# Fp16 halves of the masked exponentials: split before the turn or behind it, in the first propagate stage of a four-layer graph network

## The chip, the cores and the metric

One core of one Trainium2 chip runs the whole program in one launch. The metric is the device time of that launch in microseconds (us); lower is better. The engines are TensorE (PE, its weight loads PEld), VectorE (DVE), ScalarE (ACT), GpSimd (POOL) and SyncE (SP, which issues DMAs). Each works through its own instructions in the order in which the program gives them, and semaphores tie the engines together.

## What is computed

The reference is a stack of four graph layers on `x` (2048 x 512) with an adjacency matrix `adj` (2048 x 2048). The change lies in layer 0, which runs this twice (s = 0, 1):

```
A  = softmax of Q W2 K^T, of which each row keeps its largest entries
     until their probabilities reach 0.9, and is normalised again
R  = (adj + I) / its row sums
Xf = R @ Xf
Xa = A @ Xa
Z += Xf @ U1[s] + Xa @ U2[s]
```

The first of the two runs (s = 0) is the first propagate stage. There Xf and Xa are the same matrix.

## The kernel before

Products that need fp32 accuracy are made of fp16 halves: a value is its fp16 rounding ("high") plus the fp16 rounding of the rest ("low"), and `product` (L164 to L172) multiplies high by high, high by low, and low by high, three matmuls of 128 x 512 for each block of 128 rows of the contraction, accumulated in one PSUM bank.

`stage_select` (L903) is the propagate stage. It takes the 2048 rows in 16 tiles of 128 (index t), two tiles at a time (pair p, t = 2p, p = 0 to 7). For one tile it does the following.

- **logits** (`logits_of`, L1035): 8 matmuls into `ps_l`, a PSUM tile of 128 x 2048 fp32 in four banks.
- **peak** (VectorE, L1297): row maxima and moments of the logits; **exponential** (ScalarE, L1136): `e` = exp(logits), 128 x 2048 fp32 in SBUF, four tiles deep.
- **guess** (GpSimd), **probe**, **newton**, **leave_room**, **cut_below**, **gather_top**, **settle** (VectorE): they find each row's threshold. **cut_e** (L1469, instruction L1472) multiplies `e` by the mask.
- **turn_e** (L1046, instructions L1055): 16 fp32 transposes of 128 x 128 bring the masked `e` into `ps_l`, which the logits no longer need. **e_split** (ScalarE, L1129, instruction L1133): four casts of 128 x 512 from PSUM make the high half `et[..., 0, ...]`. **low_e** (VectorE, L1480, instruction L1485): four subtractions of 128 x 512, PSUM minus high half, make the low half.
- **attend** (L1058): 48 matmuls, A @ Xa, from `et`.
- **rows** (L1067, in two halves): 2 + 24 and 24 matmuls, R @ Xf, from `panel`, the fp16 halves of a turned adjacency panel. ScalarE makes the high half (**panel_split**, L1150), VectorE the low half (**low_panel**, L1497). The low half needs the high half.
- **take** (ScalarE, L1161: L1172 scales a finished PSUM bank into SBUF and so frees it, L1178 makes its high half), **low_out** (VectorE, L1490), **finish** (TensorE L180: 8 fp16 transposes; ScalarE L1184: copy out of PSUM, L1186: a DMA that ScalarE issues). "r" is the R side, "a" the A side.

The order on every engine is written out by hand, and it is skewed: while pair p is being sorted, pair p - 1 is turned and multiplied. TensorE's order in pair p, with t = 2p, is turn_e(t-2), rows(t, first half), finish a(t-3), finish r(t-1), turn_e(t-1), rows(t, second half), logits(t+2), attend(t-2), logits(t+3), attend(t-1), finish r(t), rows(t+1), finish a(t-2). Three waits matter here. The first half of rows(t) waits until ScalarE has taken the bank of rows(t-1), `wait(pe, out_read["r"], t)`. On ScalarE, `take("r", t-1)` stands behind the four casts of e_split(t-2), and those stand behind finish a of the pair before. On VectorE, low_e(t-1) stands behind low_panel(t+1):

```
                    if p:
                        low_out("r", t - 1)
                        low_e(t - 2)
                    newton(p, 0)
                    low_panel(t + 1)
                    if probes > 1:
                        probe(p)
                    if p:
                        low_e(t - 1)
```

In the first stage `probes` is 1. After the last pair a tail turns and multiplies tiles 14 and 15. The second stage (s = 1) is the same function without panel_split, low_panel and sum_row (the row sums of `adj`, L1158), with more work on VectorE.

Of the kernel before, what the change touches and what calls it, by code (L numbers as in the profile page):

```python
# [6 lines left out]
P = 128  # L7
N = 2048
# [43 lines left out]
def wait(eng, sem, value):  # L52

    if not isinstance(value, int) or value > 0:
        eng.wait_ge(sem, value)
# [847 lines left out]
def stage_select(nc, m, s):  # L903
# [9 lines left out]
    with ExitStack() as ctx:  # L913
# [8 lines left out]
            row_sum = sb("row_sum", [P, 2, 2])  # L922
        e = sb("e", [P, 4, N])
        et = sb("et", [P, 2, 2, T, P], F16)
        below = sb("below", [P, 2, N])
        unused = sb("unused", [P, N], F16)
        cand = sb("cand", [P, 2, segs, 8])
# [13 lines left out]
        split = {"r": sb("r_split", [P, 2, 2, D], F16), "a": sb("a_split", [P, 2, 2, D], F16)}  # L941
        turned = {"r": sb("r_turned", [P, 2, 8 * P], F16), "a": sb("a_turned", [P, 2, 8 * P], F16)}
        ps_l = m.ps("p_logits", [P, N], F32, ctx)
        ps_t = m.ps("p_turn", [P, 2, 8 * P], F16, ctx)
        ps = {"r": m.ps("p_out_r", [P, D], F32, ctx), "a": m.ps("p_out_a", [P, D], F32, ctx)}

# [6 lines left out]
        logits, max_done, e_made = sem("logits"), sem("max_done"), sem("e_made")  # L953
        cut, turned_e, e_high, e_low, kept_inv = sem("cut"), sem("turned_e"), sem("e_high"), sem("e_low"), sem("kept_inv")
        turn_ready, turn_read = sem("turn_ready"), sem("turn_read")
        moment, guessing, guessed = sem("moment"), sem("guessing"), sem("guessed")
        out_ready = {k: sem(f"{k}_ready") for k in "ra"}
        out_read = {k: sem(f"{k}_read") for k in "ra"}
# [24 lines left out]
        with nc.Block() as block:  # L983
# [50 lines left out]
            def _(pe):  # L1034
# [10 lines left out]

                def turn_e(t):  # L1046

                    pe.wait_ge(cut, t + 1)
                    pe.wait_ge(e_made, min(T, (t & ~1) + 4))
                    for c in range(4):  # L1050
                        if t % 2:
                            pe.wait_ge(e_low, 4 * (t - 1) + c + 1)
                        for j in range(4):
                            k = 4 * c + j
                            last = pe.transpose(ps_l[:, k * P:(k + 1) * P], e[:, t % 4, k * P:(k + 1) * P], m.ident32[:, :])  # L1055
                        last.then_inc(turned_e, 1)

                def attend(t):  # L1058
                    b = t % 2
                    wait(pe, out_read["a"], t)  # L1060
                    for c in range(4):
                        pe.wait_ge(e_low, 4 * t + c + 1)
                        pairs = [((et[:, b, 0, j], et[:, b, 1, j]), (xa[:, j, 0], xa[:, j, 1])) for j in range(4 * c, 4 * c + 4)]
                        last = product(pe, ps["a"][:, :], pairs, start=c == 0, stop=c == 3)
                    last.then_inc(out_ready["a"], 1)
# [27 lines left out]
                pe.wait_ge(x_loaded, 32 if first else 64)  # L1093
                for p in range(G):
                    t = 2 * p
                    if p:
                        turn_e(t - 2)
                    rows(t, 0)
                    if p > 1:
                        finish("a", t - 3)  # L1100
                    if p:
                        finish("r", t - 1)
                        turn_e(t - 1)
                    rows(t, 1)
                    if p and p < G - 1:
                        logits_of(t + 2)
                    if p:
                        attend(t - 2)
                    if p and p < G - 1:
                        logits_of(t + 3)  # L1110
                    if p:
                        attend(t - 1)
                    finish("r", t)
                    rows(t + 1, 0)
                    rows(t + 1, 1)
                    if p:
                        finish("a", t - 2)
# [8 lines left out]

            @block.scalar
            def _(act):
                def e_split(t, c):  # L1129
                    act.wait_ge(turned_e, 4 * t + c + 1)  # L1130
                    if c == 0:
                        wait(act, out_ready["a"], t - 1)
                    act.copy(et[:, t % 2, 0, 4 * c:4 * c + 4].rearrange("p j n -> p (j n)"),  # L1133
                             ps_l[:, 512 * c:512 * c + 512]).then_inc(e_high, 1)
# [60 lines left out]
                for p in range(G):  # L1195
                    t = 2 * p
                    if p:
                        for c in range(4):
                            e_split(t - 2, c)
                        take("r", t - 1)  # L1200
                    panel_split(t + 1)
                    if p > 1:
                        finish("a", t - 3)
# [19 lines left out]
                    finish("r", t)  # L1223
                    if p:
                        finish("a", t - 2)
                for c in range(4):
                    e_split(T - 2, c)
                take("r", T - 1)
# [67 lines left out]
            def _(dve):  # L1296
# [182 lines left out]

                def low_e(t):  # L1480
                    b = t % 2
                    for c in range(4):
                        dve.wait_ge(e_high, 4 * t + c + 1)
                        part = slice(4 * c, 4 * c + 4)
                        dve.tensor_tensor(et[:, b, 1, part].rearrange("p j n -> p (j n)"), ps_l[:, 512 * c:512 * c + 512],  # L1485
                                          et[:, b, 0, part].rearrange("p j n -> p (j n)"), ALU.subtract).then_inc(e_low, 1)
# [1551 lines left out]
```

## Time and profile before

| | us |
|---|---|
| median of 3 runs | 2055.71 (2055.59 to 2060.0) |
| the profiled execution | 2052.99 |
| its span, first to last instruction | 2050.9 |
| TensorE busy in the span | 1473.4 (72%) |
| VectorE busy | 1394.3 (68%) |
| ScalarE busy | 503.3 (25%) |
| GpSimd busy | 320.1 (16%) |

The span is one execution; the 2.1 us around it belong to the launch. Busy time is summed over stages with different limits, so the shares say little about one stage: in the first propagate stage, about 130 to 612 us in the span, both TensorE and VectorE are near nine tenths busy. TensorE's granted clock has two levels, 1.2 and 2.4 GHz; a granted clock of 1.00 is the upper one throughout, 0.50 the lower one.

### The profile page before, as it was taken

What the parts mean: (1) busy time and instruction counts of PE and PEld (TensorE: products, weight loads), DVE (VectorE), ACT (ScalarE), POOL (GpSimd) and SP (SyncE); (2) the same over time, 40 slices, a digit from 0 to 9 for tenths busy, and PEclk for the clock granted to TensorE, in tenths of its full rate; (3) what the DMA queues carried; (4) which work ended last, traced back from release to release, by engine and by line L of the source; (5) the groups of instructions that cost most, each with busy time, mean ns of one, the idle gap of its engine ahead of it and who ended that gap; (6) DMA issues with size and microseconds to landing.
All of it is one profiled execution on the core that took longest, in us unless ns stands there. A gap on an engine that the chain in (4) does not pass through costs nothing. (4 is left out here: it accounts for less than half of the span.)

```text
span 2050.9 us, 23212 instructions
## 1 busy us (share of the span) xinstructions
PE 1473.4 (72%) x7280; PEld 713.8 (35%) x7280; DVE 1394.3 (68%) x3770; ACT 503.3 (25%) x725; POOL 320.1 (16%) x575
## 2 busy tenths in 40 slices
PE   1256999999985457876967876188888289993354
PEld 1122444444442123433433343033334134441122
DVE  2138988888822799999999996256666325554796
ACT  3333344443321111222212212211111212221121
POOL 2212111111100301001101100012121111111552
PEclk9987999999997688898998988689999699997676
DMA  4654444443114410010111100355545344441552
GB/s 131 208 199 160 153 161 165 155 148 139 62 57 149 164 46 31 32 62 31 37 57 36 36 33 21 124 221 185 185 184 190 131 178 159 147 153 46 176 156 95
DMA packets 89348, 246.26 MB, mean 120 GB/s; under 512 B 10240, under 2 KB 10240, under 8 KB 76928
## 3 DMA queue, kind: packets, MB, share of 16 engines
q1 hardware_dynamic: 60032, 185.45, 25.6%
q10 hardware_dynamic: 25344, 46.28, 6.1%
q0 software_dynamic: 3840, 12.98, 2.1%
q8 instruction: 57, 0.93, 0.2%
q14 instruction: 75, 0.61, 0.1%
HBM read 169.05 MB, written 75.63 MB: 119 GB/s over the span
## 5 line engine op out<-in xcount | busy, mean ns | idle before, releaser
L169 PE MATMUL p_out_r<-p_xf,p_panel 128*128 128x512 f16 x512 | 200.2, 391 | 0.0
L170 PE MATMUL p_out_r<-p_xf,p_panel 128*128 128x512 f16 x512 | 199.3, 389 | 0.0
L171 PE MATMUL p_out_r<-p_xf,p_panel 128*128 128x512 f16 x512 | 198.8, 388 | 0.0
L1055 PE MATMUL p_logits<-ident,p_e 128*128 128x128 f32 x512 | 77.0, 315 | 101.6 <-DVE p_e L1472 101.6
L1139 ACT ACTIVATE p_e<-p_logits,p_table 128x2048 f32<-128x2048 f32 x32 | 62.9, 1967 | 266.9 <-DVE p_table L1305 266.9
L1253 POOL TENSOR_SCALAR p_table<-p_table 128x2 f32<-128x2 f32 x16 | 3.6, 228 | 763.5 <-ACT p_e L1139 763.5
L1404 DVE MAX8 p_cand<-p_below 128x8 f32<-128x64 f32 (+1 forms) x768 | 117.5, 232 | 2.8
L169 PE MATMUL l_o<-l_sup,l_panel 128*128 128x512 f16 x256 | 97.7, 382 | 29.6 <-DMA l_x<-x 29.6
L1322 DVE SCALAR_TENSOR_TENSOR p_unused<-p_e,p_table 128x2048 f16<-128x2048 f32 x48 | 112.7, 2348 | 8.3 <-POOL p_table L970 5.8
L1042 PE MATMUL p_logits<-k_high,qw 128*128 128x512 f16 x128 | 59.6, 465 | 78.3 <-ACT p_e L1139 65.4
L1055 PEld LDWEIGHTS p_logits<-ident,p_e 128*128 128x128 f32 x512 | 69.8, 166 | 103.8 <-DVE p_e L1472 103.8
L1133 ACT CAST p_et<-p_logits 128x512 f16<-128x512 f32 x128 | 68.4, 595 | 145.0 <-PE p_logits L1055 144.8
L169 PE MATMUL p_out_a<-p_xa,p_et 128*128 128x512 f16 x256 | 99.0, 387 | 1.6 <-ACT p_a L1172 1.6
L170 PE MATMUL p_out_a<-p_xa,p_et 128*128 128x512 f16 x256 | 98.4, 384 | 0.0
L169 PE MATMUL p_out_a<-p_xf,p_et 128*128 128x512 f16 x256 | 97.0, 379 | 1.6 <-ACT p_a L1172 1.6
L171 PE MATMUL p_out_a<-p_xa,p_et 128*128 128x512 f16 x256 | 98.1, 383 | 0.0
L1485 DVE TENSOR_TENSOR p_et<-p_logits,p_et 128x512 f16<-128x512 f32 x128 | 79.4, 681 | 27.5 <-ACT p_et L1133 27.5
L169 PE MATMUL o_y<-o_u,o_parts 128*128 128x512 f16 x256 | 97.8, 382 | 0.0
L170 PE MATMUL o_y<-o_u,o_parts 128*128 128x512 f16 x256 | 97.8, 382 | 0.0
L170 PE MATMUL l_o<-l_sup,l_panel 128*128 128x512 f16 x256 | 97.6, 381 | 0.0
L171 PE MATMUL o_y<-o_u,o_parts 128*128 128x512 f16 x256 | 97.6, 381 | 0.0
L171 PE MATMUL l_o<-l_sup,l_panel 128*128 128x512 f16 x256 | 97.5, 381 | 0.0
(318 smaller groups left out, 3234.2 us busy)
## 6 DMA issues: line engine op xcount, KB each, us to landing
p_raw_panel<-in_adj_panels SPq DMA_DIRECT2D x16, 1024.0 KB, 7.7
p_adj_row<-in_adj SPq DMA_DIRECT2D x16, 1024.0 KB, 8.2
panels<-p_panel SPq DMA_DIRECT2D x16, 1024.0 KB, 4.9
p_panel<-panels SPq DMA_DIRECT2D x16, 1024.0 KB, 5.1
o_parts<-turned SPq DMA_DIRECT2D x16, 1024.0 KB, 5.8
o_adj_row<-in_adj SPq DMA_DIRECT2D x16, 1024.0 KB, 8.2
l_panel<-panels SPq DMA_DIRECT2D x16, 1024.0 KB, 5.6
q_xt<-turned SPq DMA_DIRECT2D x2, 4096.0 KB, 14.0
```

Of the source, the lines that this page charges most:

```text
L169: pe.matmul(out, ah, bh, start=start and i == 0, stop=False)
L170: pe.matmul(out, ah, bl, start=False, stop=False)
L171: last = pe.matmul(out, al, bh, start=False, stop=stop and i == n - 1)
L1042: pe.matmul(ps_l[:, cols], q, m.k_high[:, cols], start=True, stop=False)
L1055: last = pe.transpose(ps_l[:, k * P:(k + 1) * P], e[:, t % 4, k * P:(k + 1) * P], m.ident32[:, :])
L1133: act.copy(et[:, t % 2, 0, 4 * c:4 * c + 4].rearrange("p j n -> p (j n)"), ps_l[:, 512 * c:512 * c + 512]).then_inc(e_high, 1)
L1139: act.activation(e[:, t % 4], ps_l[:, :], ACT.Exp, bias=val["neg_max"][:, par, b:b + 1], scale=L, accum_out=val["total"][:, par, b:b + 1]) ...
L1253: pool.tensor_scalar(v["goal"], v["total"], P_TOP, None, ALU.mult)
L1322: dve.scalar_tensor_tensor(out=unused[:, :], in0=e[:, (2 * p + b) % 4], scalar=val["t"][:, par, b:b + 1], in1=e[:, (2 * p + b) % 4], op0=A ...
L1404: dve.max(cand[:, b, g], below[:, b, g * width:(g + 1) * width])
L1485: dve.tensor_tensor(et[:, b, 1, part].rearrange("p j n -> p (j n)"), ps_l[:, 512 * c:512 * c + 512], et[:, b, 0, part].rearrange("p j n -> ...
```

## The change

In the first stage alone, the masked `e` (128 x 2048 fp32 in SBUF) is split before it is turned. ScalarE casts it to a new SBUF tile `halves` (one cast of 128 x 2048, `e_halves`), VectorE subtracts (one subtraction of 128 x 2048, in low_e's place), and TensorE turns both halves with 32 fp16 transposes into `ps_l`, read as fp16. ScalarE then copies the four banks to `et` bit by bit, two fp16 in an fp32 word; VectorE no longer reads PSUM for it. `turn_e` now waits for the low half, and turn_e(t-2) moves behind the first half of rows(t). On ScalarE, `take("r", t-1)` moves ahead of e_split(t-2), between the two casts of e_halves, and the second cast, for t-1, comes there too.

```diff
--- before.py
+++ after.py
@@ -922,6 +922,8 @@
             row_sum = sb("row_sum", [P, 2, 2])
         e = sb("e", [P, 4, N])
         et = sb("et", [P, 2, 2, T, P], F16)
+        if first:
+            halves = sb("halves", [P, 2, 2, N], F16)
         below = sb("below", [P, 2, N])
         unused = sb("unused", [P, N], F16)
         cand = sb("cand", [P, 2, segs, 8])
@@ -941,6 +943,7 @@
         split = {"r": sb("r_split", [P, 2, 2, D], F16), "a": sb("a_split", [P, 2, 2, D], F16)}
         turned = {"r": sb("r_turned", [P, 2, 8 * P], F16), "a": sb("a_turned", [P, 2, 8 * P], F16)}
         ps_l = m.ps("p_logits", [P, N], F32, ctx)
+        ps_h = ps_l[:, :].bitcast(F16)
         ps_t = m.ps("p_turn", [P, 2, 8 * P], F16, ctx)
         ps = {"r": m.ps("p_out_r", [P, D], F32, ctx), "a": m.ps("p_out_a", [P, D], F32, ctx)}
 
@@ -953,6 +956,7 @@
         logits, max_done, e_made = sem("logits"), sem("max_done"), sem("e_made")
         cut, turned_e, e_high, e_low, kept_inv = sem("cut"), sem("turned_e"), sem("e_high"), sem("e_low"), sem("kept_inv")
         turn_ready, turn_read = sem("turn_ready"), sem("turn_read")
+        half_high, half_low = sem("half_high"), sem("half_low")
         moment, guessing, guessed = sem("moment"), sem("guessing"), sem("guessed")
         out_ready = {k: sem(f"{k}_ready") for k in "ra"}
         out_read = {k: sem(f"{k}_read") for k in "ra"}
@@ -1045,6 +1049,18 @@
 
                 def turn_e(t):
 
+                    if first:
+                        pe.wait_ge(half_low, t + 1)
+                        pe.wait_ge(e_made, min(T, (t & ~1) + 4))
+                        for n, c in enumerate((0, 2, 1, 3)):
+                            if t % 2:
+                                pe.wait_ge(e_low, 4 * (t - 1) + n + 1)
+                            for j in range(8):
+                                k = 8 * (c % 2) + j
+                                last = pe.transpose(ps_h[:, (8 * c + j) * P:(8 * c + j + 1) * P],
+                                                    halves[:, t % 2, c // 2, k * P:(k + 1) * P], m.ident[:, :])
+                            last.then_inc(turned_e, 1)
+                        return
                     pe.wait_ge(cut, t + 1)
                     pe.wait_ge(e_made, min(T, (t & ~1) + 4))
                     for c in range(4):
@@ -1059,7 +1075,7 @@
                     b = t % 2
                     wait(pe, out_read["a"], t)
                     for c in range(4):
-                        pe.wait_ge(e_low, 4 * t + c + 1)
+                        pe.wait_ge(e_low, 4 * t + (2 * (c // 2) + 2 if first else c + 1))
                         pairs = [((et[:, b, 0, j], et[:, b, 1, j]), (xa[:, j, 0], xa[:, j, 1])) for j in range(4 * c, 4 * c + 4)]
                         last = product(pe, ps["a"][:, :], pairs, start=c == 0, stop=c == 3)
                     last.then_inc(out_ready["a"], 1)
@@ -1093,9 +1109,11 @@
                 pe.wait_ge(x_loaded, 32 if first else 64)
                 for p in range(G):
                     t = 2 * p
-                    if p:
+                    if p and not first:
                         turn_e(t - 2)
                     rows(t, 0)
+                    if p and first:
+                        turn_e(t - 2)
                     if p > 1:
                         finish("a", t - 3)
                     if p:
@@ -1126,7 +1144,23 @@
 
             @block.scalar
             def _(act):
+                def e_halves(t):
+                    if not first:
+                        return
+                    act.wait_ge(cut, t + 1)
+                    wait(act, turned_e, 4 * (t - 1))
+                    act.copy(halves[:, t % 2, 0], e[:, t % 4]).then_inc(half_high, 1)
+
                 def e_split(t, c):
+                    if first:
+                        c = (0, 2, 1, 3)[c]
+                        n = (0, 2, 1, 3).index(c)
+                        act.wait_ge(turned_e, 4 * t + n + 1)
+                        if n == 0:
+                            wait(act, out_ready["a"], t - 1)
+                        act.copy(et[:, t % 2, c // 2, 8 * (c % 2):8 * (c % 2) + 8].rearrange("p j n -> p (j n)").bitcast(F32),
+                                 ps_l[:, 512 * c:512 * c + 512]).then_inc(e_low, 1)
+                        return
                     act.wait_ge(turned_e, 4 * t + c + 1)
                     if c == 0:
                         wait(act, out_ready["a"], t - 1)
@@ -1195,9 +1229,14 @@
                 for p in range(G):
                     t = 2 * p
                     if p:
+                        e_halves(t - 2)
+                        if first:
+                            take("r", t - 1)
+                            e_halves(t - 1)
                         for c in range(4):
                             e_split(t - 2, c)
-                        take("r", t - 1)
+                        if not first:
+                            take("r", t - 1)
                     panel_split(t + 1)
                     if p > 1:
                         finish("a", t - 3)
@@ -1223,6 +1262,8 @@
                     finish("r", t)
                     if p:
                         finish("a", t - 2)
+                e_halves(T - 2)
+                e_halves(T - 1)
                 for c in range(4):
                     e_split(T - 2, c)
                 take("r", T - 1)
@@ -1479,6 +1520,11 @@
 
                 def low_e(t):
                     b = t % 2
+                    if first:
+                        dve.wait_ge(half_high, t + 1)
+                        wait(dve, turned_e, 4 * (t - 1))
+                        dve.tensor_tensor(halves[:, b, 1], e[:, t % 4], halves[:, b, 0], ALU.subtract).then_inc(half_low, 1)
+                        return
                     for c in range(4):
                         dve.wait_ge(e_high, 4 * t + c + 1)
                         part = slice(4 * c, 4 * c + 4)
```

ScalarE at the start of a pair in the steady part of the stage (p_halves is the new SBUF tile of the halves, p_et the turned halves, p_logits the PSUM tile). Before:

```order
L1184 COPY p_a_turned<-p_turn 128x512
L1186 DMA turned<-p_a_turned 128x1024
L1133 CAST p_et<-p_logits 128x512 x4
L1172 ACTIVATE p_r_50<-p_out_r,inv_row 128x512
L1178 CAST p_r_split<-p_r_50 128x512
L1150 CAST p_panel<-p_raw_panel 128x2048
L1184 COPY p_a_turned<-p_turn 128x512
L1186 DMA turned<-p_a_turned 128x1024
L1184 COPY p_r_turned<-p_turn 128x512
L1186 DMA turned<-p_r_turned 128x1024
L1133 CAST p_et<-p_logits 128x512 x4
```

The same place of the changed kernel:

```order
L1218 COPY p_a_turned<-p_turn 128x512
L1220 DMA turned<-p_a_turned 128x1024
L1152 CAST p_halves<-p_e 128x2048
L1206 ACTIVATE p_r_51<-p_out_r,inv_row 128x512
L1212 CAST p_r_split<-p_r_51 128x512
L1152 CAST p_halves<-p_e 128x2048
L1161 COPY p_et<-p_logits 128x512 x4
L1184 CAST p_panel<-p_raw_panel 128x2048
L1218 COPY p_a_turned<-p_turn 128x512
L1220 DMA turned<-p_a_turned 128x1024
L1218 COPY p_r_turned<-p_turn 128x512
L1220 DMA turned<-p_r_turned 128x1024
```

The cast of the panel (L1150 before, L1184 now) stood ahead of both waits for a turn; it now stands behind the four copies of turned halves.

TensorE at the same place, before:

```order
L180 MATMUL p_turn<-ident,p_a_split 128x128 x8
L1055 MATMUL p_logits<-ident_26,p_e 128x128 x16
L1075 MATMUL p_out_r<-p_xf,ident 128x512
...
L171 MATMUL p_out_r<-p_xf,p_panel 128x512
L180 MATMUL p_turn<-ident,p_a_split 128x128 x8
L180 MATMUL p_turn<-ident,p_r_split 128x128 x8
L1055 MATMUL p_logits<-ident_26,p_e 128x128 x16
```

And in the changed kernel:

```order
L180 MATMUL p_turn<-ident,p_a_split 128x128 x8
L1091 MATMUL p_out_r<-p_xf,ident 128x512
...
L171 MATMUL p_out_r<-p_xf,p_panel 128x512
L1060 MATMUL p_logits<-ident,p_halves 128x128 x32
L180 MATMUL p_turn<-ident,p_a_split 128x128 x8
L180 MATMUL p_turn<-ident,p_r_split 128x128 x8
L1060 MATMUL p_logits<-ident,p_halves 128x128 x32
```

The first turn of a pair moved behind the 26 matmuls of rows(t, first half), and each turn is 32 transposes where it was 16.

## Rows read from the trace of the kernel before

**Rows 1.** Four stretches: engines' busy us (count), granted clock, DMA share, GB/s.
```profile
core 0: us, PE busy (x) PEld busy (x) DVE busy (x) ACT busy (x) POOL busy (x), PEclk, DMA share, GB/s
199.50:253.80 54.30, 52.95 (x260) 26.30 (x261) 49.92 (x127) 21.83 (x28) 9.99 (x22) 0.94 0.40 141
308.84:362.22 53.38, 51.21 (x277) 25.97 (x276) 46.87 (x122) 22.77 (x30) 9.80 (x22) 1.00 0.45 158
362.22:417.30 55.08, 52.91 (x278) 26.38 (x277) 47.46 (x122) 22.84 (x30) 9.80 (x22) 0.97 0.43 153
527.37:578.25 50.88, 47.93 (x261) 24.35 (x260) 37.42 (x110) 13.27 (x21) 0.00 (x0) 1.00 0.15 57
```

**Rows 2.** Timeline of TensorE, pair 3: start, us, engine, line, names, count [idle before].
```profile
308.84 0.61 PE L180 MATMUL p_turn<-ident,p_a_split 128*128 128x128 f16 x8
309.28 1.92 PE L1055 MATMUL p_logits<-ident,p_e 128*128 128x128 f32 x16
313.37 0.38 PE L1075 MATMUL p_out_r<-p_xf,ident 128*128 128x512 f16 x1 [2.17 <-ACT p_r L1172]
...
318.98 0.61 PE L180 MATMUL p_turn<-ident,p_a_split 128*128 128x128 f16 x8
319.43 0.61 PE L180 MATMUL p_turn<-ident,p_r_split 128*128 128x128 f16 x8
319.88 1.92 PE L1055 MATMUL p_logits<-ident,p_e 128*128 128x128 f32 x16
```

**Rows 3.** Timeline of ScalarE, pair 3.
```profile
309.54 0.59 ACT L1184 COPY p_a_turned<-p_turn 128x512 f32<-128x512 f32 x1 [9.66 <-PE p_turn L180]
310.59 2.05 ACT L1133 CAST p_et<-p_logits 128x512 f16<-128x512 f32 x4 [0.47 <-PE p_logits L1055]
312.50 0.72 ACT L1172 ACTIVATE p_r<-p_out_r,inv_row 128x512 f32<-128x512 f32 x1
313.26 0.62 ACT L1178 CAST p_r_split<-p_r 128x512 f16<-128x512 f32 x1
313.79 1.89 ACT L1150 CAST p_panel<-p_raw_panel 128x2048 f16<-128x2048 f32 x1
319.68 0.59 ACT L1184 COPY p_a_turned<-p_turn 128x512 f32<-128x512 f32 x1 [4.01 <-PE p_turn L180]
...
322.08 2.05 ACT L1133 CAST p_et<-p_logits 128x512 f16<-128x512 f32 x4 [0.75 <-PE p_logits L1055]
```

**Rows 4.** Timeline of VectorE, pair 3.
```profile
307.59 2.35 DVE L1322 SCALAR_TENSOR_TENSOR p_unused<-p_e,p_table 128x2048 f16<-128x2048 f32 x1 [0.96 <-POOL p_table L970]
...
313.91 0.69 DVE L1490 TENSOR_TENSOR p_r_split<-p_r,p_r_split 128x512 f16<-128x512 f32 x1 [1.53 <-ACT p_r_split L1178]
314.52 2.47 DVE L1485 TENSOR_TENSOR p_et<-p_logits,p_et 128x512 f16<-128x512 f32 x4
316.92 0.15 DVE L1311 TENSOR_TENSOR p_table<-p_table 128x2 f32<-128x2 f32 x1
...
319.34 2.29 DVE L1497 TENSOR_TENSOR p_panel<-p_raw_panel,p_panel 128x2048 f16<-128x2048 f32 x1
322.69 2.48 DVE L1485 TENSOR_TENSOR p_et<-p_logits,p_et 128x512 f16<-128x512 f32 x4 [1.06 <-ACT p_et L1133]
```

**Rows 5.** Stretches after TensorE had stood idle, columns as in the first group.
```profile
182.35:186.67 4.32, 4.32 (x17) 2.12 (x18) 4.29 (x17) 2.04 (x3) 0.21 (x2) 0.50 0.38 159
199.48:207.15 7.67, 6.31 (x25) 3.74 (x26) 7.21 (x8) 5.32 (x7) 0.00 (x0) 0.55 0.00 1
```

**Rows 6.** Timeline of three engines after the last pair.
```profile
578.70 1.92 PE L1055 MATMUL p_logits<-ident,p_e 128*128 128x128 f32 x16
580.01 2.05 ACT L1133 CAST p_et<-p_logits 128x512 f16<-128x512 f32 x4 [0.47 <-PE p_logits L1055]
580.62 2.48 DVE L1485 TENSOR_TENSOR p_et<-p_logits,p_et 128x512 f16<-128x512 f32 x4 [10.88 <-ACT p_et L1133]
584.53 1.92 PE L1055 MATMUL p_logits<-ident,p_e 128*128 128x128 f32 x16
```

## The prediction

> **What bounds the kernel now.** I read the busy time by stretch first, then the three engines' timelines of one steady pair, then the stretches in which TensorE's clock was low. In the stretches by pair the reader is to see that TensorE is busy nearly throughout: 51.21 of 53.38 us in pair 3, at a granted clock of 1.00 [rows 1]. VectorE, at 46.87 us in the same stretch, is close behind, and its waits there are short: 0.96 us on GpSimd, 1.53 and 1.06 us on ScalarE [rows 4]. So TensorE's own order sets the pair, VectorE has some 3.5 us to spare, and ScalarE (22.77 us) is idle more than half the time.
>
> TensorE has one hole in a pair. It issues finish a at 308.84 and the turn at 309.28, and then stands idle 2.17 us before L1075 at 313.37, released by ScalarE's L1172 [rows 2]. ScalarE's timeline says why: it waits for finish a (copy at 309.54, then its DMA issue), casts the four banks from 310.59, and only then takes the bank of rows(t-1), 312.50 to 313.22 [rows 3]. The wait is ScalarE's queue, which starts anew each pair when TensorE has turned finish a.
>
> **TensorE's work.** Sixteen fp32 transposes take from 319.88 to about 321.6, the 1.92 us of the row less the overlap with the next matmul: 1.75 us. Eight fp16 transposes take 319.43 - 318.98 = 0.445 us [rows 2], so 32 of them take 1.78 us. That is no saving: an fp32 transpose costs two fp16 ones, and the change makes twice as many.
>
> **ScalarE's and VectorE's work.** Per tile ScalarE keeps four moves out of PSUM (2.05 us, L1133; the new ones copy 512 words each and I take the same) and gains one cast of 128 x 2048 from SBUF, which costs 1.89 us like L1150 [rows 3]. It has room for 3.8 us a pair; what counts is where they stand. VectorE replaces 2.47 us by one subtraction of 128 x 2048 from SBUF, 2.29 us like L1497 [rows 4]: 0.2 us a tile, covered by its spare time. If that cover were gone, the most it could give is 16 x 0.2 = 3 us.
>
> **The first wait, step by step.** In the new order ScalarE comes to the first cast of halves at 310.59, where its casts began before, as finish a still stands ahead. The cast ends at 312.48, and take r follows at 312.4 instead of 312.50. Moving take r ahead of the four copies has only put a cast of 1.89 us in their place of 2.05 us. So rows(t, first half) starts at about 313.3, as before, and TensorE is now idle from 309.28 on, 4.1 us, because the turn that filled 1.75 us of that time has moved behind the rows [rows 2, 3]. Those 1.8 us come back as work on the path.
>
> **The second wait.** Rows(t, first half) still ends at 318.98. VectorE has low_out r at 313.91 to 314.5 and low_e(t-2) to 316.8, so the first turn starts without a wait, at 318.98, and ends at 320.76; the two finishes end at 321.65. The second turn needs low_e(t-1). That is behind low_panel(t+1) on VectorE, which needs the panel's high half from ScalarE. Before, ScalarE cast the panel at 313.79, in time for 319.34 [rows 3, 4]. Now the cast is behind the four copies of the turned halves, and these wait for a turn that begins at 318.98. From finish a at 318.98 to its copy at 319.68 is 0.70 us for one group of eight [rows 2, 3], so the copies run from 319.68 to 321.73, the panel's cast from 321.6 to 323.5, low_panel from 323.5 to 325.8, low_e(t-1) to 328.0. TensorE starts the second turn at 328.05 instead of 319.88: **8.2 us later**, and idle for 6.4 us since 321.65. After that its order is as before, VectorE has more slack than before, and the next pair starts again from TensorE's finish a. So the 8.2 us are paid once in each of the seven pairs: 57.4 us. Nothing covers it. What is queued behind the waiting instructions (finish a and finish r, the row sum and take r(t) on ScalarE; leave_room and cut_below on VectorE) moves with it, and VectorE then waits some more for logits(t+2), which costs nothing while TensorE is the later one. On SP's queue the store of the panel and the load of the next one move by the same, a whole pair ahead of their use.
>
> The Trainium skill ("TensorE: Matmul & The Clock Gate", Part 1, the paragraph on engine queue depths) says that ScalarE and VectorE are strict FIFOs, while TensorE can pull weight loads ahead. By it the panel's cast can't pass the copies, and the second wait stands at 6.4 us; if it could pass them, low_e(t-1) would end at about 323.7 and the loss be 3.9 us a pair. The trace agrees: ScalarE stood idle 4.01 us before its copy of finish a at 319.68 [rows 3], with its row sum and other work queued behind.
>
> **The clock.** Pair 4 did the work of pair 3 in 55.08 instead of 53.38 us at a granted clock of 0.97 instead of 1.00 [rows 1]: the lower level, 1.2 GHz, for a stretch after the idle time, 1.7 us lost. I count four of pairs 2 to 7 at 55.0 us or more; pairs 3 and 7 (50.88 us without logits) had none. The first idle time grows from 2.2 to 4.1 us, so I charge it 1.7 us in all six: 10.2 - 6.8 = 3.4 us more (none in pair 1, which was at the lower level already, 0.94 over the pair). The second idle time is new. How much is lost behind it the trace of before doesn't show. From below: 4.32 us at 0.50, after 9.1 us of idle time, lost 2.16 us. From above: 7.67 us at 0.55 around the first turn of the stage lost 0.45 x 7.67 = 3.45 us [rows 5]. The second is nearer, since turns of e run in it too; I take 3.0 us, seven times, 21 us. That it loses nothing, as behind the 2.2 us of pairs 3 and 7, is the lower end.
>
> **The tail.** The first tail turn began at 578.70. Now ScalarE casts halves(14) from 580.01, where its first cast began, to 581.9, VectorE subtracts to 584.2, and the turn starts at 584.3. The copies of it run to 587.05, then take r(15) and its high half to 588.3, low_out r to 589.0, and low_e(15), behind it, to 591.3. The last turn starts at 591.3 instead of 584.53: 6.8 us [rows 6]. TensorE is idle 5.6 us ahead of the first tail turn; I add 3.0 us for the clock again: 9.8 us.
>
> **The sum.** 57.4 + 3.4 + 21 + 9.8 = 91.6 us. The second stage runs the same instructions as before, and the others aren't touched. The profiled execution took 2052.99 us (span 2050.9), so it would take 2144.6; the median of the runs shown is 2055.71, 2.7 us above it. I forecast 2146 us, between 2144.6 and 2147.3.
>
> **The rivals.**
> - The clock costs less: neither idle time takes it down. Then the sum is 57.4 - 6.8 + 6.8 = 57.4 us, 2110 us. For it: pair 3 came through 2.17 us of idle time at 1.00. Against it: the new ones are 4.1 and 6.4 us. Chance 0.13.
> - The clock costs more, 3.45 us and over at each second wait and at both turns of the tail: 7 x 0.45 + 2 x 3.45 - 3.0 = 7 us more, 2153 us, and up to 2160 if the first wait sometimes loses as much. Chance 0.15.
> - The panel's cast doesn't decide: raw data and buffers let it finish in time, or I read ScalarE's order wrong. Then low_e(t-1) ends at 323.7 and the pair loses 3.9 us: 27 us, with 17 us in clock and tail 2099 us. Chance 0.06.
> - The other side, faster. Mechanism: ScalarE makes halves(t-2) while TensorE is still in rows(t-1), as the mask was ready by then, and take r follows the last matmul at once, about 1.1 us after it instead of 4.5 us. The price is at most the 2.17 us of idle time in each of seven pairs and the 6.8 us of clock, 22 us, so 2034 us. It decides from the point at which the cast ends before rows(t-1), and only if the second wait stays under 2 us as well. Against it: in ScalarE's queue finish a(t-2) stands ahead, and that waits for TensorE's turn behind those same rows. Chance 0.03.
> - The changes cancel, or the new order doesn't act in the steady part: within 0.2% (4 us, about what a measurement of this kernel can tell from no change). Chance 0.02.
> - My forecast, both waits in place with the clock as charged: 0.61.
>
> **The numbers.** 2146 us. The range is 2108 to 2160: it takes in the forecast, the cheap clock and the dear clock, 0.89, less something for an error in a step, and leaves out the third, fourth and fifth rivals. Faster 0.03, same 0.02, slower 0.95.
>
> **What would show it.** Right: on TensorE an idle time of about 4 us before L1091 released by ScalarE's L1206, and one of about 6.4 us before the second group of L1060, released by VectorE's L1526; on VectorE a wait of about 4 us at L1543 for ScalarE's L1184; pairs of about 66 us; more stretches at the lower clock. Wrong: pairs of 53 us or less, or L1060 waiting for the mask; a wait at L1060 of 2 us would mean that the panel's cast was early. If the pairs come to 61.6 us with the two waits in place, only the clock was misjudged.

## The result and the profile after

| | before | changed |
|---|---|---|
| median of four executions, us | 2055.66 | 2141.49 (2138.91 to 2144.04) |
| profiled execution, us | 2052.99 | 2139.8 |
| its span, us | 2050.9 | 2137.4 |

The ratio is 1.041, 95% interval 1.039 to 1.043: slower by 86 us. The busy totals hardly moved. From the page of the changed kernel, busy time and share of the span by engine:

```profile
span 2137.4 us, 23720 instructions
PE 1502.7 (70%) x7536; PEld 731.5 (34%) x7536; DVE 1392.1 (65%) x3722; ACT 535.3 (25%) x741; POOL 320.6 (15%) x575
```

VectorE does 2 us less work, ScalarE 32 us more and TensorE 29 us more, and most of the latter is the same work at a lower clock. The other 57 of the 86.5 us by which the span grew are idle time of TensorE. The waits of the first stage (engine, line, what it waited for: us in total, times, longest):

```profile
PE p_logits L1060 <- DVE p_halves L1526: 51.8, 10, 6.7
DVE p_panel L1543 <- ACT p_panel L1184: 39.5, 8, 5.9
PE p_out_r L1091 <- ACT p_r L1206: 28.1, 7, 5.5
```

Before, the third of these was 14.3 us over the same seven pairs and the first did not exist. Stretches of the changed kernel, columns as in [rows 1]: two steady pairs, then the low stretches behind the first and the second wait of pair 3.

```profile
326.93:391.71 64.78, 54.78 (x309) 28.17 (x308) 46.81 (x116) 26.84 (x32) 9.81 (x22) 0.92 0.38 131
391.71:456.55 64.84, 54.84 (x310) 28.16 (x309) 46.83 (x116) 26.84 (x32) 9.80 (x22) 0.92 0.39 130
330.90:334.32 3.42, 3.00 (x8) 1.11 (x9) 2.47 (x2) 2.69 (x3) 0.00 (x0) 0.50 0.02 5
347.47:351.38 3.91, 3.91 (x34) 3.64 (x35) 3.15 (x12) 2.04 (x4) 0.00 (x0) 0.50 1.01 277
```

The pair takes 64.8 us where it took 53.4 or 55.1 [rows 1]. TensorE's timeline of pair 3, against [rows 2]:

```profile
326.93 0.61 PE L180 MATMUL p_turn<-ident,p_a_split 128*128 128x128 f16 x8
331.32 0.59 PE L1091 MATMUL p_out_r<-p_xf,ident 128*128 128x512 f16 x1 [3.77 <-ACT p_r L1206]
338.39 1.95 PE L1060 MATMUL p_logits<-ident,p_halves 128*128 128x128 f16 x32
340.18 0.61 PE L180 MATMUL p_turn<-ident,p_a_split 128*128 128x128 f16 x8
340.63 0.61 PE L180 MATMUL p_turn<-ident,p_r_split 128*128 128x128 f16 x8
347.47 3.60 PE L1060 MATMUL p_logits<-ident,p_halves 128*128 128x128 f16 x32 [6.23 <-DVE p_halves L1526]
```

There are both waits, 3.77 and 6.23 us (they count from the modelled end of the last matmul; from the end of its issue they are 4.0 and 6.4 us). A turn at the full clock is 1.95 us by its row, beside 1.92 us for the sixteen fp32 ones; behind the second wait the same 32 transposes take 3.60 us. ScalarE's timeline of the same time, against [rows 3]:

```profile
327.63 0.58 ACT L1218 COPY p_a_turned<-p_turn 128x512 f32<-128x512 f32 x1 [9.92 <-PE p_turn L180]
328.69 1.90 ACT L1152 CAST p_halves<-p_e 128x2048 f16<-128x2048 f32 x1 [0.47 <-ACT p_a_turned L1218]
330.49 0.68 ACT L1206 ACTIVATE p_r<-p_out_r,inv_row 128x512 f32<-128x512 f32 x1
331.73 1.89 ACT L1152 CAST p_halves<-p_e 128x2048 f16<-128x2048 f32 x1
339.04 2.05 ACT L1161 COPY p_et<-p_logits 128x512 f32<-128x512 f32 x4 [5.42 <-PE p_logits L1060]
340.95 1.93 ACT L1184 CAST p_panel<-p_raw_panel 128x2048 f16<-128x2048 f32 x1
```

ScalarE stands idle 9.92 us before finish a, though VectorE had masked both tiles for its next casts by 320.8, and 5.42 us before the copies, though the panel's raw data lie ready behind them: experiment 1 casts them 7.4 us earlier in the pair without a wait. VectorE, against [rows 4]:

```profile
332.46 2.28 DVE L1526 TENSOR_TENSOR p_halves<-p_e,p_halves 128x2048 f16<-128x2048 f32 x1
342.92 2.29 DVE L1543 TENSOR_TENSOR p_panel<-p_raw_panel,p_panel 128x2048 f16<-128x2048 f32 x1 [5.89 <-ACT p_panel L1184]
345.13 2.28 DVE L1526 TENSOR_TENSOR p_halves<-p_e,p_halves 128x2048 f16<-128x2048 f32 x1
```

The chain of the second wait can be read off: copies to 341.09, the panel's cast to 342.88, low_panel to 345.21, low_e(t-1) to 347.41, the turn at 347.47. The first pair in which something is turned (pair 1) is another matter. Its rows start 2.3 us sooner than before; the row of before comes first:

```profile
203.76 0.59 PE L1075 MATMUL p_out_r<-p_xf,ident 128*128 128x512 f16 x1 [1.35 <-ACT p_r L1172]
201.45 0.59 PE L1091 MATMUL p_out_r<-p_xf,ident 128*128 128x512 f16 x1 [5.48 <-ACT p_r L1206]
```

The tail, against [rows 6]:

```profile
648.60 0.61 PE L180 MATMUL p_turn<-ident,p_a_split 128*128 128x128 f16 x8
654.63 3.59 PE L1060 MATMUL p_logits<-ident,p_halves 128*128 128x128 f16 x32 [5.42 <-DVE p_halves L1526]
...
663.07 3.60 PE L1060 MATMUL p_logits<-ident,p_halves 128*128 128x128 f16 x32 [1.58 <-DVE p_halves L1526]
...
691.62 0.62 PE L180 MATMUL p_turn<-ident,p_a_split 128*128 128x128 f16 x8 [1.71 <-DVE p_a_split L1536]
```

Both tail turns of the halves run at the lower clock, 3.6 us each, the first 6.03 us behind finish a where it followed at once before.

### The profile page after: what moved, and what is told of

The parts are those of the page before. It is cut to its first block and busy times, and to the rows that moved or that the text cites. A ratio compares the mean times of both kernels' runs of the same rounds, so it can differ in the third digit from the quotient of the medians.

```text
span 2137.4 us, 23720 instructions
## 1 busy us (share of the span) xinstructions
PE 1502.7 (70%) x7536; PEld 731.5 (34%) x7536; DVE 1392.1 (65%) x3722; ACT 535.3 (25%) x741; POOL 320.6 (15%) x575
## 5 line engine op out<-in xcount | busy, mean ns | idle before, releaser
L169 PE MATMUL p_out_r<-p_xf,p_panel 128*128 128x512 f16 x512 | 204.0, 398 | 0.0
L170 PE MATMUL p_out_r<-p_xf,p_panel 128*128 128x512 f16 x512 | 202.2, 395 | 0.0
L171 PE MATMUL p_out_r<-p_xf,p_panel 128*128 128x512 f16 x512 | 200.3, 391 | 0.0
L169 PE MATMUL l_o<-l_sup,l_panel 128*128 128x512 f16 x256 | 98.0, 383 | 29.7 <-DMA l_x<-x 29.7
L1071 PE MATMUL p_logits<-ident,p_e 128*128 128x128 f32 x256 | 45.6, 354 | 101.0 <-DVE p_e L1513 101.0
L1046 PE MATMUL p_logits<-k_high,qw 128*128 128x512 f16 x128 | 60.0, 469 | 73.2 <-ACT p_e L1173 64.8
L1342 DVE TENSOR_REDUCE p_table<-p_logits 128x1 f32<-128x2048 f32 x32 | 73.1, 2283 | 52.7 <-PE p_logits L1047 52.7
L169 PE MATMUL p_out_a<-p_xa,p_et 128*128 128x512 f16 x256 | 99.3, 388 | 1.6 <-ACT p_a L1206 1.6
L169 PE MATMUL p_out_a<-p_xf,p_et 128*128 128x512 f16 x256 | 97.6, 381 | 1.6 <-ACT p_a L1206 1.6
L169 PE MATMUL o_y<-o_u,o_parts 128*128 128x512 f16 x256 | 97.9, 382 | 0.0
L170 PE MATMUL p_out_a<-p_xf,p_et 128*128 128x512 f16 x256 | 97.6, 381 | 0.0
L171 PE MATMUL p_out_a<-p_xf,p_et 128*128 128x512 f16 x256 | 97.4, 381 | 0.0
```

Source lines behind the costliest of these rows:

```text
L169: pe.matmul(out, ah, bh, start=start and i == 0, stop=False)
L170: pe.matmul(out, ah, bl, start=False, stop=False)
L171: last = pe.matmul(out, al, bh, start=False, stop=stop and i == n - 1)
L1046: pe.matmul(ps_l[:, cols], q, m.k_high[:, cols], start=True, stop=False)
L1342: dve.tensor_reduce(val["row_max"][:, par, b:b + 1], ps_l[:, :], AX.X, ALU.max)
```

## The experiments

My theory: both waits come from the order of the queues. The first is ScalarE's finish a, ahead of the cast and the take; the second is the panel's cast behind the copies, with low_e(t-1) behind low_panel. The lower clock comes on top. Rivals: the added work itself, the place of the turn, the clock alone, or VectorE as the bound. The experiments' ratios are to the kernel before, run again beside them on the same chip: 2051.56 us for experiments 1 to 4, 2055.09 for 5 to 7, 2056.23 for 8 and 9. A forecast in us is set beside its ratio to 2055.66 us.

**Experiment 1: the panel's cast first.** The changed kernel with

```diff
                             e_halves(t - 1)
+                        if first:
+                            panel_split(t + 1)
                         for c in range(4):
                             e_split(t - 2, c)
...
-                    panel_split(t + 1)
+                    if not (p and first):
+                        panel_split(t + 1)
```

> The changed kernel, with ScalarE's cast of the panel for t+1 ahead of the four copies of turned halves. My theory (the second wait is ScalarE's queue): the cast ends before VectorE wants it, so the wait of 3.9 us at low_panel goes, low_e(t-1) ends some 4.3 us sooner, and TensorE's second wait falls from 6.2 us to about 2 us. Seven pairs give 30 us, with the lower clock behind that wait up to 44 us: 2098 to 2111 us. Rival (what costs is the added work itself, 64 fp16 turns and two more casts a pair): no change at 2141 us, the second wait still about 6 us.

Measured: 2096.64 us, ratio 1.0206 (1.0182 to 1.0229), at the very edge of the forecast (2098 to 2111 us, a ratio of 1.021 to 1.027), 1.4 us below it in us; by the rival it would have been 1.041. TensorE in a steady pair with VectorE's low_e(t-1), and that pair's stretch:

```profile
381.79 0.58 PE L1091 MATMUL p_out_r<-p_xf,ident 128*128 128x512 f16 x1 [3.77 <-ACT p_r L1206]
390.14 1.95 PE L1060 MATMUL p_logits<-ident,p_halves 128*128 128x128 f16 x32
392.82 1.95 PE L1060 MATMUL p_logits<-ident,p_halves 128*128 128x128 f16 x32
389.78 2.28 DVE L1529 TENSOR_TENSOR p_halves<-p_e,p_halves 128x2048 f16<-128x2048 f32 x1
```

```profile
377.41:435.20 57.79, 54.02 (x310) 26.75 (x308) 46.81 (x116) 26.57 (x32) 9.80 (x22) 0.94 0.44 146
```

The second wait is gone from the steady pairs, not down to 2 us as I had expected. The rows between 381.79 and 390.14 took 8.35 us instead of 5.6, in part at the lower clock, and VectorE had finished at 392.06, before TensorE came. By these rows TensorE would have come 2.7 us sooner at the full clock and waited about 2 us: this is an estimate, and it says that the pair got its clock loss in place of that wait. The first wait is unchanged.

**Experiment 2: low_e(t-1) first.** The changed kernel with

```diff
                     newton(p, 0)
+                    if p and first:
+                        low_e(t - 1)
                     low_panel(t + 1)
                     if probes > 1:
                         probe(p)
-                    if p:
+                    if p and not first:
                         low_e(t - 1)
```

> The changed kernel, with VectorE's low_e(t-1) ahead of low_panel(t+1); ScalarE's order stays, so the panel's cast is as late as before. My theory: the low half of t-1 is done as TensorE comes to its second turn, the second wait is gone, 6.2 us and 2 us of clock a pair: 2083 us, 2097 us if the clock gives nothing back. VectorE still waits for the panel's cast, which costs nothing. Rival (the late panel itself is needed by the matrix products): the wait moves to the rows of t+1 and 2141 us stays.

Measured: 2088.83 us, ratio 1.0175 (1.0151 to 1.0198). I had expected 1.013 to 1.020 (2083 to 2097 us); the value with the clock given back in full (1.013) was missed. VectorE of one pair shows the wait where it no longer matters, and the two stretches are two pairs with the same work on TensorE:

```profile
381.75 2.29 DVE L1526 TENSOR_TENSOR p_halves<-p_e,p_halves 128x2048 f16<-128x2048 f32 x1
387.72 2.29 DVE L1543 TENSOR_TENSOR p_panel<-p_raw_panel,p_panel 128x2048 f16<-128x2048 f32 x1 [3.68 <-ACT p_panel L1184]
```

```profile
316.47:371.52 55.05, 51.28 (x310) 26.14 (x308) 46.81 (x116) 26.43 (x32) 9.79 (x22) 1.00 0.45 154
486.14:544.09 57.95, 54.18 (x309) 26.79 (x308) 46.74 (x116) 26.43 (x32) 9.86 (x22) 0.94 0.30 109
```

Two different edits, on two engines, take the same wait away. So it needs both queue positions: the panel's cast behind the copies, and low_e(t-1) behind the panel. The late panel by itself holds nobody up. At a granted clock of 1.00 the pair is 55.05 us, 1.7 us over the 53.38 of [rows 1], the turn that moved out of the first wait. The other pair lost 2.9 us more behind the first wait alone.

**Experiment 3: the turn back.** The changed kernel, with `turn_e(t - 2)` ahead of `rows(t, 0)` in the first stage too.

```diff
-                    if p and not first:
+                    if p:
                         turn_e(t - 2)
                     rows(t, 0)
-                    if p and first:
-                        turn_e(t - 2)
```

> The changed kernel, with the first turn of a pair back ahead of the first half of the rows. My theory: the turn must now wait for low_e(t-2), so the first wait grows to about 7.5 us and is released by VectorE, but the copies and the panel's cast start sooner and the second wait falls to about 1 us; the pair gets 2 us shorter, 2120 to 2130 us. Rival (the new place of the turn is what saves time): slower than 2141 us.

Measured: 2119.29 us, ratio 1.0313 (1.029 to 1.0336). Undoing this part of the change makes it 20 us faster than the changed kernel; I had forecast 2120 to 2130 us, a ratio of 1.031 to 1.036, so this too lies at the edge. TensorE in one pair, and the pair's stretch:

```profile
394.06 3.59 PE L1060 MATMUL p_logits<-ident,p_halves 128*128 128x128 f16 x32 [7.26 <-DVE p_halves L1524]
404.32 0.61 PE L180 MATMUL p_turn<-ident,p_a_split 128*128 128x128 f16 x8
405.21 1.95 PE L1060 MATMUL p_logits<-ident,p_halves 128*128 128x128 f16 x32
```

```profile
386.18:447.59 61.41, 54.15 (x310) 28.04 (x309) 46.83 (x116) 26.94 (x32) 9.79 (x22) 0.92 0.40 137
```

One wait of 7.26 us, released by VectorE, in place of 3.77 + 6.23. The pair is 61.4 us, 3.4 less; I had said 2, and 1 us for the second wait, which is none: the turn at the lower clock delays TensorE until VectorE is ready.

**Experiment 4: the waits filled.** The changed kernel, with matmuls whose results nobody reads in both waits. The output is the same, as the next A product starts that bank anew.

```diff
+                def fill(t, n):
+                    wait(pe, out_read["a"], t - 2)
+                    for i in range(n):
+                        pe.matmul(ps["a"][:, :], m.ident[:, :], xf[:, i % T, 0], start=i == 0, stop=i == n - 1)
...
+                    if p and first:
+                        fill(t, 14)
                     rows(t, 0)
...
                         finish("r", t - 1)
+                        if first:
+                            fill(t, 26)
                         turn_e(t - 1)
```

> The changed kernel, with matmuls without a use in both waits of TensorE (14 and 26 of 128x512 into the bank of the A product, which is free then and is started anew later). Both waits stay as they are in place and cause, but the granted clock should stay at 1.00 in the pairs. My theory, of which the lower clock costs some 3.6 us a pair: 2116 us. Rival (the clock costs little, the waits are all): 2141 us, or more if the matmuls get in the way.

Measured: 2117.37 us, ratio 1.0314 (1.0292 to 1.0337), where I had said 2116 us. A pair:

```profile
384.52:445.97 61.45, 60.08 (x350) 29.86 (x348) 46.81 (x116) 26.55 (x32) 9.80 (x22) 1.00 0.39 138
```

Forty matmuls more and 3.4 us less. At a granted clock of 1.00 the changed order costs 61.45 - 53.38 = 8.07 us a pair, and the clock 64.84 - 61.45 = 3.39 us. This splits the loss. Pairs 2 to 7 grew by 61.7 us, and 6 x 8.07 = 48.4 us of it are longer idle time. The other 13.3 us are clock: 6 x 3.39 = 20.3 us less the four times 1.7 us that the kernel before lost too. The rest of the 81.3 us by which the stage grew lies in pair 1 (8.6 us) and the tail (11.0 us), which this does not split.

**Experiment 5: finish a behind the take.** The changed kernel with ScalarE's

```diff
                         if first:
                             take("r", t - 1)
+                            if p > 1:
+                                finish("a", t - 4)
                             e_halves(t - 1)
...
                     finish("r", t)
-                    if p:
+                    if p and not first:
                         finish("a", t - 2)
```

and the same in the tail, where the take and finish a now stand between the two casts of halves.

> The changed kernel, with ScalarE's finish a of the pair before moved behind take r(t-1) in the first stage, in the steady pairs and in the tail, so that the first cast of halves runs while TensorE is still in the rows. My theory (the first wait is ScalarE's queue, held by finish a): TensorE's first wait falls from 3.8 us to about 0.7 us and needs no lower clock behind it; the second wait stays near 6 us, as the panel's cast is where it was. Some 3.4 to 5 us a pair and 5 us in the tail: 28 to 40 us less than the changed kernel, a ratio to the kernel before of 1.020 to 1.028. Rival (the first wait is for the cast of halves or for VectorE): the wait stays at 3.8 us and the ratio at 1.041.

Measured: 2103.79 us, ratio 1.0239 (1.0223 to 1.0254), in the middle of the forecast. TensorE:

```profile
325.50 0.38 PE L1091 MATMUL p_out_r<-p_xf,ident 128*128 128x512 f16 x1 [0.42 <-ACT p_r L1206]
331.11 1.95 PE L1060 MATMUL p_logits<-ident,p_halves 128*128 128x128 f16 x32
340.18 3.24 PE L1060 MATMUL p_logits<-ident,p_halves 128*128 128x128 f16 x32 [6.23 <-DVE p_halves L1532]
```

The first wait is down to 0.42 us, the second stays at 6.23. The two waits are separate, and the first came from ScalarE's queue: finish a ahead of the take.

**Experiments 6 and 9: all three moves,** as in 1 and 5, with low_e(t-1) right behind low_e(t-2). The kernel was run twice.

```diff
                         low_e(t - 2)
+                    if p and first:
+                        low_e(t - 1)
                     newton(p, 0)
```

> The changed kernel with three moves: the panel's cast ahead of the four copies, finish a behind take r(t-1), and VectorE's low_e(t-1) right behind low_e(t-2). My theory: both waits go, 0.7 us is left of the first; the granted clock stays at 1.00; pairs of 51.9 us where the kernel before has 53.4 or 55.1; the tail no longer than before. Some 15 us faster than the kernel before, a ratio of 0.992. Rival (VectorE, in the pair for 49 us of work and gaps, becomes the bound, or the split in e's own layout costs by itself): 0.998 to 1.01.

> The same kernel as the one with three moves, run a second time, as its five timed executions lay 10 us above its profiled one. If that belongs to the kernel, the same picture comes again: the stage ends as early as in the profile, and the timed executions lie near 2046 us. If it was chance, they come near 2036 us.

Measured: 2045.88 us, ratio 0.9955 (0.9942 to 0.9968), and the second time 2045.22 us, 0.9946 (0.9928 to 0.9964). Faster than the kernel before, by 10 us and not by 15; the ratio lies between my forecast (0.992) and the rival's (0.998 or more). The pairs came as expected, 51.70 us for 51.9, with 0.42 us of the first wait left, and VectorE, at 47.77 us, did not become the bound. A pair of the first and of the second run of the kernel:

```profile
306.21:357.91 51.70, 51.28 (x309) 26.09 (x308) 47.77 (x116) 26.66 (x32) 9.81 (x22) 1.00 0.47 164
```

```profile
307.49:359.19 51.70, 51.28 (x310) 26.10 (x309) 47.77 (x116) 26.69 (x32) 9.81 (x22) 1.00 0.48 164
```

The profiled execution of the first was 2035.63 us and lay 10 us below its timed ones; in the second it was among them, so 2046 us belongs to the kernel and the fast profile was one lucky execution. Of the difference between the two profiles, 2.9 us had come by the end of the first stage, and most of the rest is in a stage which no edit touches, the output of layer 0. That stage in the first and in the second profile:

```profile
1324.00:1600.00 276.00, 234.91 (x1120) 104.96 (x1120) 168.28 (x320) 51.73 (x80) 52.99 (x64) 0.95 0.48 176
```

```profile
1327.00:1609.00 282.00, 242.14 (x1120) 106.82 (x1120) 168.27 (x320) 50.78 (x79) 52.89 (x63) 0.93 0.47 172
```

The same 1120 matmuls, 7.2 us more of TensorE's busy time, and a granted clock of 0.93 instead of 0.95. From its first to its last L169 that stage took 248 us in the first profile and 252 to 256 us in each of the other ten of this study.

The last finish a of the first stage came at 594.77 and 597.70 us, 15.5 and 12.6 us sooner than the 610.28 of the kernel before. So the stage itself gave 13 to 16 us of the 15 forecast. The second profiled execution was only 7.6 us shorter than the one before, so 5 us of its gain were lost behind the stage, where nothing was changed. Why is not shown.

**Experiments 7 and 8: the kernel before with another order of ScalarE.** No halves, no fp16 turns. In 7 ScalarE takes r(t-1) ahead of the casts, with finish a behind the take; 8 moves the take alone. The diff is that of 8, which makes the same move in the tail.

```diff
                     if p:
+                        if first:
+                            take("r", t - 1)
                         for c in range(4):
                             e_split(t - 2, c)
-                        take("r", t - 1)
+                        if not first:
+                            take("r", t - 1)
```

> The kernel before, without halves and with fp32 turns, in which ScalarE takes r(t-1) ahead of the four casts and finish a follows behind the take. My theory (what there was to gain is the wait of 2.2 us before the rows and the lower clock behind it, and both come from ScalarE's order alone): no wait is left, pairs of 51.2 us, about 22 us less than before, a ratio of 0.989 to 0.991, at least as fast as the three moves with halves. Rival (the fp32 turns split behind the turn hold the pair through VectorE's wait for the casts): 0.998 to 1.002.

> The kernel before, in which ScalarE takes r(t-1) ahead of the four casts, with finish a left where it is. My theory: the take then ends at about 2.5 us after finish a begins on TensorE, while the fp32 turn runs until 2.2 us after it, so some 0.3 us are left of the wait of 2.2 us and no lower clock follows it; pairs of 51.3 us, a ratio of 0.990 to 0.993, nearly all of what both moves gave (0.991). Rival (finish a held the take, and its move did the work): pairs above 53 us, 0.997 or more.

Measured: 2036.7 us, ratio 0.991 (0.9897 to 0.9923), for both moves; 2037.91 us, 0.9907 (0.9888 to 0.9925), for the take alone. A pair of 7, and one of 8:

```profile
304.67:355.72 51.05, 51.05 (x278) 26.01 (x277) 47.12 (x122) 22.76 (x30) 9.80 (x22) 1.00 0.48 165
```

```profile
305.42:356.88 51.46, 51.21 (x278) 26.00 (x276) 47.26 (x122) 22.76 (x30) 9.80 (x22) 1.00 0.47 164
```

In 7 TensorE is busy for the whole pair. By the ratio 7 lies at the upper end of its forecast (0.989 to 0.991) and 8 inside its own (0.990 to 0.993). One part of the change, the take ahead of the casts, is worth 19 us by itself; the last finish a of the stage came 14.5 us sooner in its profile. The halves and the turns in fp16, with the waits all but taken out, make the pair 51.70 us instead of 51.05 or 51.46 and the program 8 or 9 us slower than these two. The profiles don't bear out that all of this is the halves: the last finish a of the stage came at 592.86 us in 7 and 595.75 in 8, so it moved by -1 to +5 us, and the rest lies where the programs are the same. The fastest kernels of this study are these two, and the timing does not tell them apart.

## Why the prediction was right, and which of its terms were not

- **The bound.** TensorE's order set the pair, with ScalarE idle half the time and VectorE with spare time. Experiment 7 agrees: without waits the pair is TensorE's busy time, 51.05 us.
- **The turns.** 32 fp16 transposes 1.78 us against 1.75 for 16 in fp32: the rows say 1.95 and 1.92 us, the same 0.03 us apart.
- **Casts and subtractions.** 1.89, 2.05 and 2.29 us were taken over from like instructions; they came to 1.90, 2.05 and 2.28.
- **The first wait.** 4.1 us of idle time released by the take: 3.77 us by the profile's count, 4.0 from the end of issue. Experiment 5 showed the cause.
- **The second wait.** 6.4 us, low_e(t-1) behind low_panel behind the panel's cast: 6.23 us by the profile's count, 6.4 from the end of issue, and every link of the chain is in the timelines. VectorE's own wait at low_panel was forecast at about 4 us and came to 5.89: the copies, and with them the panel's cast, came 1.3 us later than in the sum, as the rows before them ran in part at the lower clock. Experiments 1 and 2 broke it in two places. Together with the moved turn I charged 8.2 us a pair; experiment 4 has 8.07.
- **Pair 1.** I charged it like the others, 11.2 us with the clock; the finish a that ends pair 1 moved from 253.82 to 262.43, 8.6 us. In that pair no finish a stands ahead of the take, and the rows no longer stand behind a turn that began late (at 199.48 [rows 5]): they began at 201.45 instead of 203.76. This was overlooked, and it is 2.3 of the 2.6 us.
- **The clock, mis-sized.** 1.7 + 3.0 us a pair were charged for both waits; experiment 4 has 3.39 (1.5 behind the first wait and 1.9 behind the second, by the starts of rows and turns in the two profiles). The stretch behind the second wait lost half of 3.91 us, 1.96 us, less even than the 2.16 us which I had set as the lower of the two measured bounds. The choice of the nearer row, 3.45 us, was the error: it was the first turn of the stage, where a second idle time of 1.35 us followed at once. The reading of that row was wrong too: 0.45 x 7.67 counts idle time as lost, and 0.45 times its 6.31 us of busy time is 2.8 us. Pairs 2 to 7 grew by 61.7 us instead of 70.6, and 7.9 of the difference is this term.
- **The tail.** 9.8 us charged, 11.0 measured (43.0 us from its finish a to the last one, 32.0 before). The first tail turn began 6.03 us behind finish a where I had 6.05; the second 14.5 us behind it instead of 13.05, as the copies followed a turn at the lower clock.
- **The rest.** The stage grew by 81.3 us, 10 us under the 91.6 us of the sum. The span grew by 86.5; the other 5.2 us lie behind the stage, where the program is the same, and are spread over what follows (the lag is 82.2 us at the start of layer 0's output stage and 83.7 at its end). Experiments 6 and 9 show scatter of that size there, but what made these 5.2 us was not tried. They hid half of my error, so it is in part luck that 2141 us came so close to 2146.

The 2.7 us added for the step from the profiled execution to the median were not borne out in size: the changed kernel's median is 1.7 us above its profiled execution.

## What to carry to other kernels

Before moving an operation, walk through the whole queue into which it goes: here a cast which had been early on an engine with time to spare fell behind four copies that wait for a turn, and the engine, idle more than half the time, held up the busiest one for 6 us a pair. A change of several parts should be split before it is judged: one part of this one, the take ahead of the casts, made the kernel 0.9% faster alone, while the whole made it 4% slower. And an idle time on TensorE can cost more than its length, so count the clock behind it; but take the price from a stretch with the same idle time before and the same work after it, leave the idle time inside that stretch out of the sum, and give the price a range, as it differed here from pair to pair.

## What the runs showed of the hardware

- Useless matmuls paid. Forty of 128 x 512 in two waits kept the granted clock at 1.00 and made the pair 3.4 us shorter, 61.45 instead of 64.84 us.
- An idle time of 3.77 us before the rows was followed by different losses. In experiment 2 one pair stayed at 1.00 and took 55.05 us, another was at 0.94 and took 57.95, with the same instructions on TensorE. In the changed kernel the same idle time lost about 1.5 us in a steady pair, in experiment 1 about 2.7 us (8.35 us of rows instead of 5.6).
- The clock lost behind idle time did not grow in step with its length. One idle time of 7.26 us went with 54.15 us of TensorE's busy time in a pair of experiment 3, and 3.77 + 6.23 us with 54.84 us in the changed kernel, where experiment 6 has 51.28 us at 1.00: 2.9 and 3.6 us lost.
- The output stage of layer 0 ran at 0.95 or 0.93 in two profiles of one kernel, 7 us apart. A gain of 10 us in another stage can be hidden or doubled by that in a single execution.
